# Expert stage: the down product of one expert stands behind the gate and up products of the next

## The edit

The down product of an expert moves behind the gate and up products of the next one, on TensorE, and with it the copy of its result (`send`) and the split of the down weights (`split_down`) to the following round on ScalarE and GpSimd. `hT` gets two buffers; the gated product is written in place over `act_g`, and the dequantized weights over `wm`. The order of loads on SyncE changes. The turns of the second layer's weights go to the start of TensorE's round, their halves behind the first gating.

```diff
--- before.py
+++ after.py
@@ -1040,12 +1040,11 @@
         xs = sb("xs", [P, 2, 2, D], BF16)
         xsT = [sb(f"xsT{k}", [P, 2, DC, CAP], BF16) for k in range(2)]
         act_g = [sb(f"act_g{k}", [P, CAP]) for k in range(2)]
-        h = [sb(f"h{k}", [P, CAP]) for k in range(2)]
-        hT = sb("hT", [P, 2, 3, CAP], BF16)
+        hT = [sb(f"hT{k}", [P, 2, 3, CAP], BF16) for k in range(2)]
         eo = [sb(f"eo{k}", [P, D]) for k in range(2)]
         wstage = sb("estage", [P, D])
         wr = sb("er", [P, D])
-        wm, dq = sb("em", [P, D]), sb("edq", [P, D])
+        wm = sb("em", [P, D])
         wscale = sb("escale", [P, D // MXB])
         wamax, winv = sb("eamax", [P, D // MXB]), sb("einv", [P, D // MXB])
         wst_in = sem("wst_in")
@@ -1101,45 +1100,51 @@
                 sp.wait_ge(xs_ps, 2)
                 load_xs(1)
 
+                def send(t):
+                    for s in range(2):
+                        sp.wait_ge(eo_done, 2 * t + s + 1)
+                        sp.dma_start(eout_d[bass.ds(t * CAP + s * P, P), :], eo[s][:, :]).then_inc(eo_out[s], 16)
+
                 def part(t, k):
                     if not last_of(t, E):
-
                         sp.wait_ge(gu_hi, 2 * t + 2)
                         sp.wait_ge(gu_lo, 2 * t + 2)
                         load_w(t + 1)
-                        sp.wait_ge(dn_hi, t + 1)
-                        sp.wait_ge(dn_lo, t + 1)
-                        load_down(t + 1)
-
-                    if not isinstance(t, int) or t < E - 2:
-                        sp.wait_ge(xs_ps, 2 * t + 4)
-                        load_xs(t + 2)
                     if later(t, 1):
                         sp.wait_ge(sq_ps, t)
                         load_squares(t)
                     if not last_of(t, E):
                         sp.wait_ge(round_done, t + 1)
                         load_mx(t + 1)
-                    for s in range(2):
-                        sp.wait_ge(eo_done, 2 * t + s + 1)
-                        sp.dma_start(eout_d[bass.ds(t * CAP + s * P, P), :], eo[s][:, :]).then_inc(eo_out[s], 16)
+                    if not isinstance(t, int) or t < E - 2:
+                        sp.wait_ge(xs_ps, 2 * t + 4)
+                        load_xs(t + 2)
+                    if later(t, 1):
+                        send(t - 1)
+                    if not last_of(t, E):
+                        sp.wait_ge(dn_hi, t + 1)
+                        sp.wait_ge(dn_lo, t + 1)
+                        load_down(t + 1)
                 repeat(sp, Steps(sp, None), E, part, unroll=2, tail=2)
+                send(E - 1)
                 for s in range(2):
                     sp.wait_ge(eo_out[s], E * 16)
 
             @block.gpsimd
             def _(pool):
-                def part(t, _):
+                def split_down(t):
                     pool.wait_ge(dn_hi, t + 1)
                     pool.tensor_tensor(dn[:, LO, 0:2, :], down_raw[:, 0:2, :], dn[:, HI, 0:2, :], ALU.subtract)
                     pool.tensor_tensor(dn[0:I - 256, LO, 2, :], down_raw[0:I - 256, 2, :],
                                        dn[0:I - 256, HI, 2, :], ALU.subtract).then_inc(dn_lo, 1)
+
+                def part(t, _):
                     pool.wait_ge(round_done, t + 1)
+                    pool.tensor_tensor(blocks(wm[:, :]), blocks(wr[:, :]), wide(wscale[:, :], MXB),
+                                       ALU.mult).then_inc(dq_done, 1)
                     if later(t, 1):
-                        pool.wait_ge(wT_ps, t)
-
-                    pool.tensor_tensor(blocks(dq[:, :]), blocks(wr[:, :]), wide(wscale[:, :], MXB),
-                                       ALU.mult).then_inc(dq_done, 1)
+                        split_down(t)
+                split_down(0)
                 repeat(pool, Steps(pool, None), E, part)
 
             @block.scalar
@@ -1181,35 +1186,41 @@
                 slots_of(0, 0)
                 split_down(0)
 
+                def send(t):
+                    for s in range(2):
+                        act.wait_ge(out_ps, 2 * t + s + 1)
+                        if later(t, 1):
+                            act.wait_ge(eo_out[s], t * 16)
+                        act.activation(eo[s][:, :], bank[4 + s][:, :], ACT.Copy).then_inc(eo_done, 1)
+
                 def part(t, k):
                     for m, (_, rows) in enumerate(IC):
                         act.wait_ge(gu_ps, 3 * t + m + 1)
                         if later(t, 1) or m >= 2:
-                            act.wait_ge(h_done, 3 * t + m - 1)
+                            act.wait_ge(hT_hi, 3 * t + m - 1)
+                            act.wait_ge(hT_lo, 3 * t + m - 1)
                         act.activation(act_g[(k + m) % 2][0:rows, :], bank[(k + m) % 2][0:rows, 0:CAP], ACT.Silu
                                        ).then_inc(silu_done, 1)
+                        if m == 0 and later(t, 1):
+                            mx_hi(t - 1)
+                            squares_hi(t - 1)
                         act.wait_ge(h_done, 3 * t + m + 1)
-                        if later(t, 1):
-                            act.wait_ge(out_ps, 2 * t)
-                        act.activation(hT[0:rows, HI, m, :], h[(k + m) % 2][0:rows, :], ACT.Copy).then_inc(hT_hi, 1)
+                        if later(t, 2):
+                            act.wait_ge(out_ps, 2 * t - 2)
+                        act.activation(hT[k][0:rows, HI, m, :], act_g[(k + m) % 2][0:rows, :], ACT.Copy
+                                       ).then_inc(hT_hi, 1)
                         if m == 1 and not last_of(t, E):
                             split(t + 1, 1 - k, 0)
                     if not last_of(t, E):
                         slots_of(t + 1, 1 - k)
                         split(t + 1, 1 - k, 1)
-                    for s in range(2):
-                        act.wait_ge(out_ps, 2 * t + s + 1)
-                        if later(t, 1):
-                            act.wait_ge(eo_out[s], t * 16)
-                        act.activation(eo[s][:, :], bank[4 + s][:, :], ACT.Copy).then_inc(eo_done, 1)
-                        if s == 0 and later(t, 1):
-                            mx_hi(t - 1)
-                            squares_hi(t - 1)
-                    if not last_of(t, E):
-                        split_down(t + 1)
+                    if later(t, 1):
+                        send(t - 1)
+                        split_down(t)
                 repeat(act, Steps(act, None), E, part, unroll=2, tail=2)
                 mx_hi(E - 1)
                 squares_hi(E - 1)
+                send(E - 1)
 
             @block.vector
             def _(dve):
@@ -1236,6 +1247,8 @@
                             dve.wait_ge(dq_done, t)
                         mx_scales(dve, st, wstage[:, :], wamax[:, :], wscale[:, :], winv[:, :])
                     if n == 1:
+                        if later(t, 1):
+                            dve.wait_ge(wT_ps, t)
                         mx_round(dve, st, wstage[:, :], winv[:, :], wr[:, :], wm[:, :])
                     if n == 2:
                         dve.tensor_tensor(wr[:, :], wr[:, :], wm[:, :], ALU.subtract).then_inc(round_done, 1)
@@ -1261,24 +1274,22 @@
                 def part(t, k):
                     for m, (_, rows) in enumerate(IC):
                         dve.wait_ge(silu_done, 3 * t + m + 1)
-                        if later(t, 1) or m >= 2:
-                            dve.wait_ge(hT_hi, 3 * t + m - 1)
-                            dve.wait_ge(hT_lo, 3 * t + m - 1)
-                        dve.tensor_tensor(h[(k + m) % 2][0:rows, :], act_g[(k + m) % 2][0:rows, :],
-                                          bank[(k + m) % 2][0:rows, CAP:2 * CAP], ALU.mult).then_inc(h_done, 1)
+                        gated = act_g[(k + m) % 2][0:rows, :]
+                        dve.tensor_tensor(gated, gated, bank[(k + m) % 2][0:rows, CAP:2 * CAP], ALU.mult
+                                          ).then_inc(h_done, 1)
                         mx_piece(t, k, m)
+                        if m == 0 and later(t, 1):
+                            mx_low(t - 1)
+                            squares_low(t - 1)
                         dve.wait_ge(hT_hi, 3 * t + m + 1)
-                        if later(t, 1):
-                            dve.wait_ge(out_ps, 2 * t)
-                        dve.tensor_tensor(hT[0:rows, LO, m, :], h[(k + m) % 2][0:rows, :], hT[0:rows, HI, m, :],
+                        if later(t, 2):
+                            dve.wait_ge(out_ps, 2 * t - 2)
+                        dve.tensor_tensor(hT[k][0:rows, LO, m, :], gated, hT[k][0:rows, HI, m, :],
                                           ALU.subtract).then_inc(hT_lo, 1)
                     if not last_of(t, E):
                         slots_of(t + 1, 1 - k)
                         for n in range(2):
                             split(t + 1, 1 - k, n)
-                    if later(t, 1):
-                        mx_low(t - 1)
```

(38 more changed lines are left out.)

## The computation

```python
buf = jnp.zeros((E, CAPACITY, H), x.dtype).at[sorted_e, pos].set(x[sorted_t], mode='drop')
g = jax.nn.silu(jnp.einsum('ech,ehi->eci', buf, w_gate))
u = jnp.einsum('ech,ehi->eci', buf, w_up)
expert_out = jnp.einsum('eci,eih->ech', g * u, w_down)
```

## Where the time went without the edit

| | |
|---|---|
| median of 3 runs | 2279.23 us |
| the profiled execution | 2282.14 us, span 2280.4 us |
| mean granted TensorE clock | 0.947 |
| busy over the span: TensorE, VectorE, ScalarE, GpSimd | 87%, 64%, 25%, 35% |
| first and last start of the gate and up matmuls | 632.4 us, 863.7 us |
| busy in 730 to 760 us (30 us): TensorE, VectorE, ScalarE, GpSimd | 27.97, 24.34, 19.12, 8.80 us |

### Its profile

One profiled execution on the slowest core, in us unless ns is written; L12 is line 12 of the kernel. 1 busy time (PEld: TensorE's weight loads), 2 busy tenths in 40 slices (PEclk: granted clock), 3 DMA queues, 4 the chain that ended last, 5 costly groups with the idle time before them and its releaser, 6 DMA issues. The chain is left out here.

```text
span 2280.4 us, 35910 instructions
## 1 busy us (share of the span) xinstructions
PE 1992.1 (87%) x12303; PEld 1120.2 (49%) x12303; DVE 1457.7 (64%) x2430; ACT 572.3 (25%) x1085; POOL 802.0 (35%) x632
## 2 busy tenths in 40 slices
PE   6862898899789993999988899599999999999998
PEld 1221445645467772666656666344444444444443
DVE  8967667774268884444545443377676777767774
ACT  1112122312156662323223233111111111111111
POOL 4545433343022234333334342033333333333332
PEclk9995899999999996999999999899999999999999
DMA  8737231312177774656567665223232232223322
GB/s 275 245 119 243 92 139 66 109 64 71 46 246 254 257 248 123 162 151 163 149 179 166 153 156 128 63 47 74 64 68 65 61 74 64 64 62 67 73 56 56
DMA packets 363336, 282.85 MB, mean 124 GB/s; under 512 B 249766, under 2 KB 274342, under 8 KB 363248
## 3 DMA queue, kind: packets, MB, share of 16 engines
q1 hardware_dynamic: 353104, 260.12, 41.9%
q0 software_dynamic: 10144, 21.53, 3.1%
HBM read 166.68 MB, written 62.70 MB: 101 GB/s over the span
## 5 line engine op out<-in xcount | busy, mean ns | idle before, releaser
L2124 PE MATMUL bank<-gateT,xqT 128*128 128x512 bf16 x1200 | 277.4, 381 | 37.1 <-DMA xqT<-mxb 20.4
L2124 PE MATMUL bank<-upT,xqT 128*128 128x512 bf16 x1200 | 275.4, 379 | 0.0
L2136 PE MATMUL bank<-downT,mhT 128*128 128x512 bf16 x1200 | 269.3, 382 | 6.6 <-DMA mhT<-hb 6.6
L2124 PEld LDWEIGHTS bank<-gateT,xqT 128*128 128x128 bf16 x1200 | 115.5, 98 | 186.7 <-DVE hraw L2076 26.0
L2005 POOL TENSOR_TENSOR hq<-hr,hscale 128x1024 f32<-128x1024 f32 x50 | 95.6, 1911 | 288.3 <-DVE hr L2086 288.3
L2136 PEld LDWEIGHTS bank<-downT,mhT 128*128 128x128 bf16 x1200 | 117.6, 98 | 150.4 <-DMA mhT<-hb 7.1
L2124 PEld LDWEIGHTS bank<-upT,xqT 128*128 128x128 bf16 x1200 | 117.2, 98 | 141.8
L2076 DVE TENSOR_TENSOR hraw<-mact,bank 128x512 f32<-128x512 f32 x100 | 68.4, 684 | 179.5 <-ACT mact L2039 179.5
L2035 ACT ACTIVATE hb<-hq 128x1024 bf16<-128x1024 f32 x50 | 52.8, 1057 | 439.5 <-POOL hq L2005 439.5
L1542 POOL TENSOR_TENSOR V<-arow,V 128x512 bf16<-128x512 f32 (+1 forms) x96 | 110.0, 1175 | 144.0 <-ACT V L1600 143.4
L1787 PE MATMUL bank<-xgT,wT 128*128 128x400 bf16 x768 | 140.6, 348 | 18.5 <-DVE xgT L1677 12.7
(11 more groups left out here) (255 smaller groups left out, 3507.2 us busy)
## 6 DMA issues: line engine op xcount, KB each, us to landing
crow<-in_ctx SPq DMA_DIRECT2D x32, 512.0 KB, 4.7
arow<-in_ctx SPq DMA_DIRECT2D x32, 512.0 KB, 4.1
gu_raw<-in_L_ffn_w_gate SPq DMA_DIRECT2D x16, 704.0 KB
gu_raw<-in_L_ffn_w_up SPq DMA_DIRECT2D x16, 704.0 KB, 6.2
slots_d<-zeros SPq DMA_DIRECT2D x4, 2048.0 KB
xs<-slots_d SPq DMA_DIRECT2D x16, 512.0 KB, 4.2
down_raw<-in_L_ffn_w_down SPq DMA_DIRECT2D x16, 512.0 KB, 4.5
eout_d<-eo SPq DMA_DIRECT2D x32, 256.0 KB, 2.1
```

The lines of the kernel that those rows point to most:

```text
L2124: ins = pe.matmul(bank[2 * u + v][:, :], xqT[k][:, a, c, :], w[:, h, c, i0:i0 + D], start=n == 0, stop=n == 11)
L2136: ins = pe.matmul(bank[6 + k][:, :].rearrange("p (r q) -> p r q", r=4), hT[j][:, a, c, :], downT[:, h, 2 * j + c // 4:16:4, c % 4, :], sta ...
```

## Forecast, written ahead of the run

The prediction took the order of loads on SyncE to decide: 18.6 us per expert for 13 experts, +51 us, about +4 at the end, perhaps 2 returned by filled gaps; 2279 + 53 is 2332 us, range 2305 to 2350.

## Timing with the edit

Run time went up by 2.6%.

| | before | after |
|---|---|---|
| median of 4 runs each | 2279.64 us | 2340.51 us (2331.83 to 2343.57) |
| ratio of after to before | | 1.0262, 95% interval 1.0238 to 1.0286 |
| span of the profiled execution | 2280.4 us | 2341.8 us |
| mean granted TensorE clock | 0.947 | 0.935 |
| one round, mean of the 13 from the third gate product to the sixteenth | 14.76 us | 18.33 us |

The kernel is slower by 61 us. The starts of the gate products give the rounds: before (855.93 - 664.02) / 13, after (905.41 - 667.13) / 13. Of the 61.4 us between the two spans, the 13 rounds take 13 x 3.57 = 46.4 us, the end of the stage 9.3, the first two rounds 2.4, the start of the stage 0.7 and all that follows it 2.6.

What follows compares the result with a forecast made beforehand.

Steps and rivals of the forecast that it cites:

- The main cause: SyncE's in-order loads: the down load waits for a late split, and the next gate load stands behind it, 3.9 us later.
- the gap of 0.93 us on TensorE: Wait before the down product for the last gated half; filled by the previous expert's down product, but less than this won.
- near 5.5 us after the gate product begins: Issue of the next gate load on SyncE, behind a down load near 4.6 us; 3.9 us later than before.
- behind 704 KB: The next gate load queues behind 704 KB instead of 256 KB, an estimated 1.1 us.
- all but 1.1 us of the delay: ScalarE's 1.09 us idle before the last gated half absorbs that much of the slip.
- 3.9 + 1.1 - 1.1: Per expert: later gate load issue, plus longer queue, minus ScalarE's absorbed idle time, added to 14.7 us.
- 18.6 us a round: Predicted time per expert, from 14.7 us, for the 13 experts from the third to the fifteenth.
- nearly no time to spare: Before, gate weights asked for 1.53 us after the gate product began (739.54) were split by ScalarE at 744.93.
- both terms: The gate load's later issue on SyncE, 3.9 us, and its queueing behind 704 KB, 1.1 us.
- 13 rounds would add 51 us: Experts from the third to the fifteenth at 18.6 us each instead of 14.7: +51 us.
- The 2 us that the filled gaps would return: TensorE's gaps, filled by the moved down product, return little, perhaps 2 us.
- The end of the stage would add about 4 us: The last down product waits for its own late weights, about +4 us.

## Afterwards

### Why the prediction held, and where its terms did not

The forecast was 2332 us, 2305 to 2350; measured were 2340.5 us. The main cause is the one that it named. In the changed kernel SyncE, which issues in order, sends the load of the down weights, which waits for GpSimd's low half of the weights before, ahead of the next expert's gate load. ScalarE, in order too, then waits for the gate weights (32.3 us in 13 rounds, 0.8 us before), and all behind it slips. With the down load put behind the gate and up loads, and nothing else undone, the kernel took 2300.65 us instead of 2340.51, and a round 15.19 us instead of 18.33. With only the gate load put behind the down load in the kernel before, it took 2393.68 us instead of 2281.52. So the order of the loads makes some 40 of the 61 us. Most of the rest comes from the new order of the work itself: 9.4 us at the end of the stage, and 0.43 us a round.

Point by point:

- The forecast held that the gap of 0.93 us on TensorE would not be won, since VectorE's splits end just before the next gate product: right. With the loads in time (the down load behind the gate and up loads) a round was 15.19 us, longer than the 14.76 before, and every gate product waited for VectorE's last split. Two low halves of 0.69 and 0.68 us came into VectorE's way from the first gating to that split; with both cut to 8 columns a round was 14.45 us.
- The gate load would go out near 5.5 us after the gate product begins, 3.9 us later than before: over the 13 rounds it was 4.8 us in the mean instead of 1.7, so 3.1 later. Two steps of this were off, in opposite directions. GpSimd's low half ended 3.26 us into the product instead of 5.45, 2.2 us earlier and not 1; the two down loads held the gate load back by 1.2 to 1.7 us and not 0.9.
- It would come 1.1 us later still, behind 704 KB, and all but 1.1 us of the delay would count: the time from its issue to its split was 6.3 us in the mean instead of 5.4, and the split stood 11.1 us into the product instead of 7.1. Of this the rounds took over all but 0.5 us. The forecast 3.9 + 1.1 - 1.1 = 3.9 us a round stands against 3.13 + 0.93 - 0.49 = 3.57 measured, and 18.6 us a round against 18.33: the errors have opposite signs, so the sum is nearer than its terms.
- That there is nearly no time to spare is so in the kernel before: in the three rounds where ScalarE waited for the gate weights, it split them 5.4 to 5.8 us after the issue. It is not so in the new order of products with the loads in time. There the gate load goes out with the gate product, and ScalarE turns to the weights 7.4 us later, where some 4.6 would do: 2.8 us to spare. With the wait for GpSimd kept ahead of the gate load but the down load behind it, the gate load went out 3.6 us into the product, and the round was 15.51 us, 0.3 more than without the wait. So the wait alone is nearly free, and the down load ahead of the gate load costs 2.8 us a round. The forecast, which priced both terms against the kernel before, did not see this.
- 13 rounds would add 51 us: they added 46.4, and the first two 2.4. The 2 us that the filled gaps would return did not show; no part of the stage became shorter.
- The end of the stage would add about 4 us: this is the term that was mis-sized most, it added 9.3. The last down product started 7.0 us later against the last gate product, behind the previous expert's product and the split of its own weights, and took 6.43 us instead of 4.05, as TensorE's granted clock had fallen in the 4.73 us of idle time before it. With the loads in time the same 9.4 us were lost, so this part comes from the new order of products and not from that of the loads.

The lower clock is not a second main cause. The gate products took up to 10.84 us instead of 8.03, and the granted clock was 0.92 instead of 1.00 in the rounds. But the round is a ring over the engines: from ScalarE's first split of the gate weights through its later work, GpSimd and SyncE to the next gate load, 12.0 us, and from there to the next split, 6.3. The first part holds no product: from a split in a round with a gate product of 10.36 us it took 12.0 us (748.96 to 760.97), from one in a round with 8.03 us 12.2 (769.15 to 781.38). With the loads in time the clock was back at 1.00 without any other help, so the fall follows from the waiting. Only the last down product pays for it, 2.4 us. The remaining 2.6 us lie behind the stage. That stretch took 1406.1 us before and 1408.7 after, and between 1401.7 and 1408.7 in the profiled executions of all six kernels, so they are not put down to the change.

### What to carry to other kernels

When a product is moved one round later, every load that waits for its buffers moves too; in a queue that issues in order, look at what stands behind that load, and put first the load that is needed first. When a transfer is late, find the whole ring from its issue round to its next issue, over all engines: its length is the round, and what is not in it (here both products and the clock) costs nothing. "No wait in the profile" bounds an arrival from above only. And the spare time of a load belongs to one order of the work: where the order changes, read it anew, from a run in which the engine does wait.

### What the runs showed of the hardware

A small operation of VectorE was held by GpSimd. The scales of the second layer's weights, 16 columns, took 0.96 us at 742.54 before and ended at 743.50, with GpSimd's low half of the down weights (742.31 + 1.15 = 743.46):

```profile
741.83 0.68 DVE L93 TENSOR_REDUCE eamax<-estage 128x16 f32<-128x512 f32 x1
...
742.31 1.15 POOL L1135 TENSOR_TENSOR dn<-down_raw,dn 96x512 bf16<-96x512 f32 x1
742.54 0.96 DVE L95 TENSOR_SCALAR escale<-eamax 128x16 f32<-128x16 f32 x1
```

After, GpSimd is through by then:

```profile
745.45 0.17 DVE L95 TENSOR_SCALAR escale<-eamax 128x16 f32<-128x16 f32 x1
```

In the kernel before with its gate load late, the two overlapped again, and the operation took 1.08 us. Over the unchanged kernel's 16 rounds it was 0.88 to 1.08 us in 14. The Trainium skill, in "SBUF — State Buffer", section "SBUF: two separate sides", says that GpSimd and a VectorE instruction in a two-port mode, or with both inputs in SBUF, share one pair of ports under an exclusive lock, and that whoever comes second blocks for the whole instruction. These traces agree: 0.17 us free, 0.88 to 1.08 us held until GpSimd's end, while the reduction ahead of it, partly beside GpSimd too, took 0.68 us in both kernels. The 0.8 us no longer lost fit what the two low halves did: they take 1.3 us together, and VectorE's way grew by only 0.56 us, from 10.98 us (741.49 to 752.47) before to 11.54 us (747.11 to 758.65) with the loads in time.

The gate load of 704 KB took 4.5 to 4.7 us from issue to split with no large load just ahead of it, in rounds where ScalarE waited for it, and 5.2 to 8.2 us with the down load's 704 KB issued 1.2 to 1.7 us ahead. The Trainium skill, in "DMA: Bandwidth & Descriptors", section "Queues, rings and completion order", says that each DMA engine consumes the descriptors of an issuing engine's ring in ring order; the later arrival agrees with that. Why it was 5.2 us in some rounds and 8.2 in others stays open.
